# Two mixture-of-experts layers: batch 0's attention ahead of batch 1's, and the slot table in two parts

## The edit

- Attention, layer 0: the queues of TensorE, VectorE, ScalarE and GpSimd are reordered so that groups 0 and 1 go on to their outputs, statistics and routing ahead of most of groups 2 and 3. PSUM banks are dealt out anew, and two scratch tiles (SQ, OTM) get memory of their own, no longer inside the buffer of the rows to be scattered.
- Table: dve_early computes rows and experts of the first nine tiles from batch 0's counts; dve_table computes the other 30. SyncE and TensorE load the entries into registers in lots (9, 10, 10, 10) rather than one by one, and SyncE issues the eight padding writes after the nine early loads, not between them.
- Experts: the up matrices are copied into four staging buffers rather than two, the first four copies ahead of dve_route of batch 1 (layer 0) or of dve_table (layer 1); in layer 0 the weighting moves from VectorE to ScalarE; 12 output buffers instead of 8.
- GpSimd, layer 0: the root (pool_rstd) for group 2 stands behind 8 scatters and that for group 3 behind 12; before, both stood behind 4. In layer 1 dve_early moves ahead of the recurrences of groups 2 and 3.

```diff
-NXS, NYS = 13, 8
+NXS, NYS, NWS = 13, 12, 4
+LOTS = [(0, EARLY)] + [(j, min(j + 10, SLOT_TILES)) for j in range(EARLY, SLOT_TILES, 10)]
...
-            for j in range(EARLY):
-                load(j)
-                if j < EXPERTS:
-                    if j == 0:
-                        sp.wait_ge(s[f"padrow_{l}"], 1)
-                    row = sp.value_load(CNTI[0:1, l, 0, j:j + 1], min_val=j * REG, max_val=j * REG + TOKENS)
-                    sp.dma_start(slots_d[l][bass.ds(row, P), :], PAD[:, :]).then_inc(s[f"pads_{l}"], 16)
-            sp.wait_ge(s[f"scat1_{l}"], 16 * BT * TOP)
-            sp.wait_ge(s[f"pads_{l}"], 16 * EXPERTS)
-            for j in range(EARLY, SLOT_TILES):
-                load(j)
+            for i, (first, end) in enumerate(LOTS):
+                if i == 0:
+                    sp.wait_ge(s[f"rows0_{l}"], 1)
+                    sp.wait_ge(s[f"scat0_{l}"], 16 * BT * TOP)
+                elif i == 1:
+                    pads()
+                    sp.wait_ge(s[f"rows1_{l}"], 1)
+                    sp.wait_ge(s[f"scat1_{l}"], 16 * BT * TOP)
+                    sp.wait_ge(s[f"pads_{l}"], 16 * EXPERTS)
+                sp.load(held[0:end - first], TBL[0:1, l, 0, first:end])
+                for j in range(first, end):
+                    load(j, held[j - first])
...
-            for g in range(GROUPS):
-                pool_rstd(pool, 0, g)
-            pool.wait_ge(s["bias"], 1)
-            for g in range(GROUPS):
...
+            pool_rstd(pool, 0, 0)
+            pool_rstd(pool, 0, 1)
+            pool.wait_ge(s["bias"], 1)
+            biased(0)
+            pool_rstd(pool, 0, 2)
+            biased(1)
+            pool_rstd(pool, 0, 3)
+            biased(2)
+            biased(3)
             pool_rstd(pool, 1, 0)
             pool_rstd(pool, 1, 1)
...
-            pool_scatter(pool, 0, 0, range(0, 2))
+            pool_scatter(pool, 0, 0, range(0, 4))
             pool_rstd(pool, 1, 2)
+            pool_scatter(pool, 0, 0, range(4, 6))
             pool_rstd(pool, 1, 3)
-            pool_scatter(pool, 0, 0, range(2, BT))
+            pool_scatter(pool, 0, 0, range(6, BT))
             pool_scatter(pool, 0, 1, range(BT))
...
             turn(0)
             turn(1)
             project(0)
+            project_v(0)
+            project(1)
+            project_v(1)
+            kv_sum(0)
             turn(2)
-            project(1)
-            kv_sum(0)
-            turn(3)
             project(2)
             kv_sum(1)
+            turn(3)
+            attend(0)
+            project_v(2)
+            attend(1)
             project(3)
-            attend(0)
-            attend(1)
-            kv_sum(2)
             turn_out(0)
             turn_out(1)
+            project_v(3)
+            output(0)
+            kv_sum(2)
+            output(1)
             kv_sum(3)
-            output(0)
-            output(1)
+            pe_turn(pe, 0, 0)
+            pe_turn(pe, 0, 1)
             attend(2)
+            pe_logits(pe, 0, 0)
             attend(3)
+            pe_rank(pe, 0, 0)
             turn_out(2)
             turn_out(3)
-            pe_turn(pe, 0, 0)
-            pe_turn(pe, 0, 1)
-            pe_logits(pe, 0, 0)
             output(2)
-            pe_rank(pe, 0, 0)
             output(3)
...
+            link(V.tensor_tensor(steps, past, SDIF[:, l, 0:ns].unsqueeze(1).to_broadcast(full), ALU.mult))
+            link(V.tensor_reduce(TR[:, 0, 0:EARLY], steps, AX.X, ALU.add))
+            V.scalar_tensor_tensor(TBL[:, l, 0, 0:EARLY], JIDX[:, 0:EARLY], float(P), TR[:, 0, 0:EARLY],
+                                   ALU.mult, ALU.add).then_inc(s[f"rows0_{l}"], 1)
+            with nc.allow_low_precision(reason="whole numbers below 2**24: exact"):
+                V.tensor_reduce(TBL[:, l, 1, 0:EARLY], past, AX.X, ALU.add).then_inc(s[f"table0_{l}"], 1)
...
             kv_block(0)
             attended(0)
             attended(1)
+            features(2)
+            projected(0)
+            stats_in(1, 0, "x1a", 1)
             features(3)
-            kv_block(1)
-            projected(0)
             projected(1)
...
             stats_in(1, 1, "x1a", 2)
-            attended(2)
-            attended(3)
             ln_norm(v, 1, 0, xrow, pbrow)
             ln_norm(v, 1, 1, xrow, pbrow)
+            kv_block(1)
+            attended(2)
             dve_route(v, 0, 0, chain)
             dve_weights(v, 0, 0, chain)
             dve_slots(v, 0, 0, chain)
+            attended(3)
+            dve_early(v, 0, chain)
             projected(2)
+            stats_in(1, 2, "x1a", 3)
             projected(3)
-            stats_in(1, 2, "x1a", 3)
             stats_in(1, 3, "x1a", 4)
-            dve_early(v, 0, chain)
             ln_norm(v, 1, 2, xrow, pbrow)
             ln_norm(v, 1, 3, xrow, pbrow)
+            for j in range(NWS):
+                stage(j)
             dve_route(v, 0, 1, chain)
             dve_weights(v, 0, 1, chain)
             dve_slots(v, 0, 1, chain)
             dve_table(v, 0, chain)
-            dve_ffn(v, 0)
+            for j in range(NWS, SLOT_TILES):
+                stage(j)
...
             dve_slots(v, 1, 0, chain)
+            dve_early(v, 1, chain)
             recurrence(2)
             recurrence(3)
```

More of the change, by code:

```diff
@@ L156, in two_layers @@
         XT = [sb(f"XT{i}", [P, P]) for i in range(2)]
-        WS = [sb(f"WS{i}", [P, HID0]) for i in range(2)]
+        WS = [sb(f"WS{i}", [P, HID0]) for i in range(NWS)]
         H = [sb(f"H{i}", [P, HID0]) for i in range(2)]
@@ L164, in two_layers @@
         Q, K = BQ[:, 0], BQ[:, 1]
[L166 to L172, removed]
+        v_bank = [bank[3], bank[7], bank[3], bank[2]]
+        num_bank = [bank[6], bank[7], bank[3], bank[4]]
+        den_bank = [bank[0], bank[1], bank[2], bank[5]]
+        turn_bank = [[bank[0], bank[1], bank[2], bank[5]], [bank[0], bank[1]] * 2]
+        logit_bank = [[bank[6], bank[6]], [bank[2], bank[3]]]
+        rank_bank = [[bank[7], bank[7]], [bank[7], bank[7]]]
         s = {}
         names = """x0 x1 x2 x3 wqkv wproj small wawx const dest w0 w1 dumped out
-          xnT_ps xnT q k v rq rk q2 k2 q3 k3 s3 r3 vr kv kvb
-          num rden ot oT_ps o proj xb x1a bias_ps bias wk bd rsc alam
-          t3_ps t3 r_ps i_ps r i e t2 sq at msq ix bt yscan yT xc""".split()
+          xnT_ps xnT q k v rq rk q2 k2 q3 k3 vr kv kvb
+          num ot oT_ps o proj xb x1a bias_ps bias wk bd rsc alam
+          t3_ps t3 r_ps i_ps r i e t2 sq ix yscan yT xc stats aggr chain""".split()
         for n in names:
             s[n] = sem("s_" + n)
-        for n in ["stats", "aggr", "ve", "rstd", "norm", "xt_ps", "xt", "staged", "up", "gel", "gated", "y", "ys"]:
+        for n in [f"{n}{ln}" for n in ("ve", "rstd", "norm") for ln in range(4)]:
+            s[n] = sem("s_" + n)
+        for n in ["xt_ps", "xt", "staged", "up", "gel", "gated", "y", "ys"]:
             s[n] = sem("s_" + n)
@@ L186, in two_layers @@
         for l in range(2):
-            for n in """nT_ps nT logit_ps lg exps ex sel rank_ps slot row copy scat0 scat1 rows padrow pads table
-              mse rms sum half
-              yl0 yl1 yl2 yl3 res chain""".split():
+            for n in """nT_ps nT logit_ps lg exps ex sel rank_ps slot row copy scat0 scat1 rows0 rows1 padrow pads table0 table1
+              mse rms sum
+              yl0 yl1 yl2 yl3 res""".split():
                 s[f"{n}_{l}"] = sem(f"s_{n}_{l}")
@@ L205, in sp_ffn, with load @@
             B = l * SLOT_TILES
-            sp.wait_ge(s[f"rows_{l}"], 1)
-            sp.wait_ge(s[f"scat0_{l}"], 16 * BT * TOP)
-            def load(j):
+            held = [sp.alloc_register(f"row{u}_{l}") for u in range(HELD)]
+            def load(j, reg):
                 a = B + j
-                row = sp.value_load(TBL[0:1, l, 0, j:j + 1], min_val=0, max_val=XROWS - P)
+                row = sp.snap(reg, min_val=0, max_val=XROWS - P)
                 if a >= NXS:
@@ L451, in act_ffn @@
                 gelu(a)
-                if l == 1 and a > B:
+                if a > B:
                     weigh(a - 1)
-            if l == 1:
-                weigh(B + SLOT_TILES - 1)
+            weigh(B + SLOT_TILES - 1)
         @block.scalar
@@ L487, in attention_out @@
                 act.wait_ge(s["oT_ps"], g + 1)
-                act_copy(act, O[:, g // 2, 1 + (g % 2) * GT:1 + (g % 2 + 1) * GT], v_bank[g][:, :],
+                act_copy(act, O[:, g // 2, 1 + (g % 2) * GT:1 + (g % 2 + 1) * GT], den_bank[g][:, :],
                          "o")
             turned(0)
[L491 to L494, removed]
+            turned(1)
+            squares(0)
+            squares(1)
+            turned(2)
+            squares(2)
+            turned(3)
             attention_out(0)
             attention_out(1)
-            attention_out(2)
-            attention_out(3)
+            squares(3)
             act_turned(act, 0, 0)
@@ L502, in _ @@
             act_exps(act, 0, 0)
```

(128 more changed lines are left out.)

192 lines of the change are left out of this document (74 added, 118 removed).

## The program it belongs to

```python
x = x + attn0(layernorm(x))      # [2, 1024, 128], 16 heads; linear attention, conv over 3 tokens, projection
x = x + moe0(layernorm(x))       # router 128 -> 8 experts, top 2, gelu(x @ w1[e]) @ w2[e], hidden 512
x = x + attn1(layernorm(x))      # gated linear recurrence along the sequence
x = x + moe1(layernorm(x))       # top 2 of 8, (gelu(x @ g0[e]) * (x @ g1[e])) @ lin[e], hidden 256

# attn0, per head: q, k = relu, + eps, normalized to sum 1, cubed, normalized again
kv  = einsum('bhnd,bhne->bhde', k, v)            # over all the tokens of a batch
out = einsum('bhnd,bhde->bhne', q, kv) / einsum('bhnd,bhd->bhn', q, k.sum(2))
# attn1: y[t] = at[t] * y[t-1] + bt[t]
```

## Baseline

| | us |
|---|---|
| median of 3 runs (range) | 356.32 (354.92 to 358.51) |
| the profiled execution, its own time | 357.25 |
| its span | 355.5 |
| busy: TensorE / VectorE / ScalarE / GpSimd | 232.1 / 193.0 / 121.1 / 182.1 |
| TensorE busy from 117 to 176 us (layer 0's slot tiles) | 59.00 of 59 |
| TensorE busy from 283 to 333 us (layer 1's slot tiles) | 47.77 of 50 |
| TensorE busy from 80 to 100 us | 5.61 of 20 |
| GpSimd busy from 80 to 100 us | 15.13 of 20 |

### One profiled run, no edit

The page is one execution under the profiler, slowest core; times in us unless marked ns, Lnnn a source line. Parts: engine busy times, 40 slices in busy tenths (PEclk is TensorE's granted clock), DMA queues, the critical chain, the costliest instruction groups (busy, mean ns, idle before and its releaser), DMA issues.

```text
span 355.5 us, 6521 instructions
## 1 busy us (share of the span) xinstructions
PE 232.1 (65%) x1648; PEld 210.4 (59%) x1648; DVE 193.0 (54%) x657; ACT 121.1 (34%) x269; POOL 182.1 (51%) x205
## 2 busy tenths in 40 slices
PE   2859698744088999999901846326209799999200
PEld 1647697734078999999901323315208699999100
DVE  3687626846613334344317997893863355565040
ACT  1436103021033444444500549303103466666100
POOL 5151002187777754554525506068777777766320
PEclk9988988965579999999965768555556999999755
DMA  7999000011254333221044000000124543331291
GB/s 210 145 398 358 1 2 0 3 46 52 61 120 107 97 93 83 65 66 32 24 115 122 3 0 0 0 31 30 52 74 105 113 111 103 93 89 43 59 259 38
DMA packets 35829, 30.25 MB, mean 85 GB/s; under 512 B 5038, under 2 KB 31930, under 8 KB 35794
## 3 DMA queue, kind: packets, MB, share of 16 engines
q1 hardware_dynamic: 30672, 21.16, 22.9%
q0 software_dynamic: 4544, 8.47, 7.4%
q10 hardware_dynamic: 578, 0.21, 0.3%
HBM read 18.18 MB, written 12.55 MB: 86 GB/s over the span
## 4 chain that ended last, share of the span: by engine, by line
PE 31%; issue 18%; POOL 13%; DVE 13%; SPq 9%; DMA 8%; ACT 4%; POOLq 1%; DVEq 0%; ACTq 0%
PE bank L619 8%; PE bank L629 8%; POOL expert_out L295 8%; POOL slots L287 4%; PE bank L581 3%; PE bank L564 3%; DMA BQ<-expert_out 3%; SPq L211 2%; SPq L220 2%; SPq L221 2%; SPq L214 2%; PE bank L725 2%; DVE XN L823 2%; DMA XS<-slots 2%; POOL RSTD L270 1%
## 5 line engine op out<-in xcount | busy, mean ns | idle before, releaser
L295 POOL DMA_INDIRECT expert_out<-YS,XS x78 | 77.6, 995 | 44.7 <-DVE YS L1001 25.9
L619 PE MATMUL bank<-XT,WS 128*128 128x128 f32 x624 | 86.2, 283 | 0.0
L287 POOL DMA_INDIRECT slots<-PBF,SL x64 | 65.2, 1018 | 38.8 <-DVE SL L897 20.6
L619 PEld LDWEIGHTS bank<-XT,WS 128*128 128x128 f32 x624 | 79.1, 199 | 0.8 <-DVE WS L995 0.6
L629 PE MATMUL bank<-W,H 128*128 x468 | 65.6, 277 | 0.6 <-DVE H L1007 0.6
L629 PEld LDWEIGHTS bank<-W,H 128*128 128x128 f32 x468 | 59.0, 193 | 0.8 <-issue 0.8
L995 DVE COPY WS<-W 128x512 f32 x78 | 35.2, 451 | 35.2 <-issue 27.7
L270 POOL TENSOR_TENSOR RSTD<-VE,NEGHALF 128x4 f32<-128x4 f32 x16 | 16.8, 1056 | 55.4 <-DVE VE L818 55.4
L612 PE MATMUL bank<-IDENT,XS 128*128 128x128 f32 x78 | 23.2, 297 | 27.1 <-DMA XS<-slots 27.1
L404 ACT ACTIVATE XT<-bank 128x128 f32<-128x128 f32 x78 | 21.3, 273 | 44.9 <-PE bank L612 44.8
L435 ACT ACTIVATE H<-bank 128x512 f32<-128x512 f32 x39 | 23.3, 597 | 25.6 <-PE bank L619 25.6
(11 more groups left out here) (175 smaller groups left out, 342.7 us busy)
## 6 DMA issues: line engine op xcount, KB each, us to landing
W<-in_wpack SPq DMA_DIRECT2D x14, 512.0 KB, 11.2
XS<-slots SPq DMA_DIRECT2D x78, 65.0 KB, 2.0
BQ<-expert_out SPq DMA_DIRECT2D x16, 256.0 KB, 4.9
slots<-PAD SPq DMA_DIRECT2D x32, 65.0 KB, 4.3
expert_out<-YS,XS POOLq DMA_INDIRECT x78, 2.3
X<-in_x SPq DMA_DIRECT2D x4, 256.0 KB, 5.3
slots<-PBF,SL POOLq DMA_INDIRECT x64, 2.4
out<-X SPq DMA_DIRECT2D x4, 256.0 KB, 2.4
```

Source lines behind the costliest of these rows:

```text
L287: nc.gpsimd.indirect_dma_start(slots_d[l][:, :], bass.IndirectOffsetOnAxis(SL[:, l, t, k:k + 1], 0), PB[:, k, t, :], None, bounds_check=XR ...
L295: nc.gpsimd.indirect_dma_start(ys_d[l][:, :], bass.IndirectOffsetOnAxis(XS[a % NXS][:, CH:CH + 1].bitcast(i32), 0), YS[a % NYS][:, :], Non ...
L619: last = nc.tensor.matmul(bank[2 + a % 3][:, ks], WS[a % 2][:, ks], XT[a % 2][:, :], start=True, stop=True)
```

## Measured

The kernel now needs 2.2% more time.

| | before | after |
|---|---|---|
| median, us (range, 4 runs each) | 355.62 (354.55 to 358.51) | 362.86 (360.25 to 364.74) |
| profiled execution, its own time | 357.25 | 362.40 |
| its span | 355.5 | 360.6 |

The kernel became slower: ratio 1.0225, 95% interval 1.0179 to 1.027. By the ratio that is 8.0 us, between the medians 7.2; the forecast was 355.0 (348.0 to 359.5).

The account below looks back on a forecast made before the run. The prediction took GpSimd and its queue order to bound the kernel before the change. Layer 0's -1 and layer 1's about +0.5 summed to -0.5 us; with something for a quicker batch 0 it said 355.0 us, range 348.0 to 359.5.

Parts of the forecast that it names:

- The step that failed: Layer 0's experts: loads without padding writes between them bring the ninth product to about 117 us from 118.2; layer 0: -1.
- TensorE's own pace: Expert loops from the tenth tile: 1.45 us per tile, 1.9 in layer 0, sets the end and stays untouched.
- the dispatch: GpSimd, layer 0: group 3's root done at 81, batch 1's rows near 92.4, scatters end near 113, against 112.2.
- The clock after the gap: Layer 1, tenth tile: TensorE, idle some 6 us, may restart at 1.92 us for eight passes, not 1.06: about +0.5 us.
- Batch 0's 6 us: Layer 0: without waits for groups 2 and 3, batch 0's first scatter starts near 63.5 us, 6 earlier.
- the strongest way to the other side: Batch 0's rows by 59 us, dispatch ends near 108, layer 1's clock warm: about 350 us; chance of faster 0.34.

## Afterwards

### Why the prediction was wrong

- **The main cause, which the prediction left out.** The change reads the table into registers in lots of ten. One lot on SyncE takes 2.2 us (a single read 0.27), and the second lot stands in its queue behind the wait for batch 1's scatters, so both expert loops get their tenth tile about 2 us later than with single reads (118.84 against 116.95 us, 285.89 against 283.36); further lots on VectorE and TensorE stop the loops. With single reads put back the changed kernel went from a ratio of 1.0225 to 1.0045, 6.4 of 8 us. With SyncE's lots alone put into the kernel before, it took 1.0112 times its time. With just that second lot of each layer moved ahead of the wait, 3.6 us came back. The prediction named the lots nowhere in its sum: the diff showed fewer and larger loads, no row had a price for one, and it was taken as free.
- **The step that failed, as it was put:** loads without the padding writes between them bring the ninth product to about 117 us from 118.2, and TensorE's own pace sets the rest. That took the tenth load to follow the dispatch at once. The scatters landed at 114.37, the read took until 116.64, the load went out at 116.82, and the tenth transpose, for which the ninth product waits, came at 118.84; the product began at 119.32. In layer 1 the tenth transpose was put near 284 and came at 285.89.
- **The clock after the gap.** The prediction allowed +0.5 us for it in layer 1 and nothing in layer 0. There TensorE's work on the early tiles ended at 109.6, it stood idle for 9.2 us, and the granted clock was 0.50 from 114 to 122 us. With filler products in the gap the clock stayed up, and the eleventh transpose came 1.1 us sooner in that layer and 1.0 in layer 1; the whole kernel gained only about 1 us from them (361.73 against 362.86, intervals overlapping), as a lot on TensorE itself took back what layer 1 had gained. With single reads, which is nearer to what the prediction had in mind, the early tiles of layer 1 ended at 277.1 and TensorE stood idle for 6.2 us, as forecast (277 and some 6); but the next two tiles then took 2.7 us more than at the full clock, not 0.5, and in layer 0 2.3.
- **The steady loops: from the tenth tile on "TensorE's own pace" was to set the end, "untouched".** That was wrong too. Between the eleventh and the last transpose the changed kernel lost another 0.9 us in layer 0 (3.2 less 2.3) and 2.3 us in layer 1 (5.4 less 3.1). In layer 1 TensorE waited 1.01 us for a gating product queued behind a lot on VectorE and 1.05 us behind a lot of its own, in layer 0 0.69 us behind a lot of its own. With single reads the spacing in layer 1 was 1.45 us throughout, once the clock was back.
- **What was right: the dispatch.** First scatter forecast at 63.5, came at 62.97; root for group 3 done at 81, was at 80.3; batch 1's rows 92.4, came at 91.96; dispatch end 113, came at 113.0. Batch 0's 6 us do not reach batch 1, which cannot be ranked without group 3's root. Its input is ready at 75.5, 2.8 us later than before the change (72.7), and it then waits another 3.7 us behind scatters: even without that wait batch 1's rows would have come no sooner than before, at about 88.2 (an estimate from the same 11.7 us from the root to the rows; before the change 88.3). That explains why the change gains nothing there, not why it loses: with the root behind ten scatters the kernel took 362.43 us, which cannot be told from the changed kernel. Part of the agreement is luck. Batch 0's normalization was 5 us earlier than forecast (46.4 against 51.5), and from there to the first scatter it took 16.6 us, not 12: group 2's attention now stands in TensorE's queue ahead of batch 0's logits and takes 3.4 us, at a granted clock of 0.50, and the logits take 3.56 us where they took 2.25.
- **What was behind the strongest way to the other side:** that an earlier dispatch and a warm clock are worth several microseconds (350 us). The direction was right, once the lots are gone: single reads, the earlier root and filler products gave 351.75 us, ratio 0.99. But that kernel has filler products, which the change did not; with single reads alone the change still lost 1.6 us, so the order of batches and the split table have not been shown to gain by themselves.
- **Open:** of the 3.2 us that layer 0's experts lost in the profiled execution, 2.2 do not reach layer 1's first scatter (233.75 against 232.72). The last return scatter of layer 0 starts 3.2 us later (182.61 against 179.40), GpSimd's first sum of the outputs loaded back only 1.6 (190.69 against 189.05). Whether that belongs to the change or to one execution was not tried. The price of ScalarE's weighting in layer 0, of the four staging buffers and of the twelve output buffers was not measured by itself; with single reads alone 1.6 us of the loss remain for all of them with the clock. How the 2.8 us that single reads give back beyond the moved lot divide between VectorE's lots and TensorE's was not tried either.

### What to carry to other kernels

A bulk read of a table into registers costs less than its single reads together (here 2.15 us for ten on SyncE, against ten times 0.27), but it is indivisible: put it ahead of the wait whose end it would follow, or read one entry per tile where the queue has slack. After such a change, look at what an engine's queue does between the semaphore that ends last and the instruction that it releases; this time is in the queue's rows and not in any busy time. And work that is done early but runs dry before the rest arrives lets TensorE's clock fall, so it returns part of its gain.

### What the runs showed of the hardware

- A read of nine or ten table entries from SBUF into registers took 2.15 us on SyncE, 2.22 on VectorE and 2.38 on TensorE in the median, a single one 0.27 to 0.30.
- The lots come in two kinds. Of the 24 in the changed kernel, 17 took 1.92 to 2.54 us and seven 0.97 to 1.16. The table is one row of 156 entries of four bytes: 39 rows and 39 experts for each layer. The seven short lots begin at entries 0, 48, 68 and 136, the 17 long ones at 9, 19, 29, 39, 58, 78, 87, 97, 107, 117, 126 and 146. So every lot that begins at a multiple of four entries (16 bytes) was short, and no other; the kernel with filler products has the same seven. The two reads of eight counts, which also begin at such a place, took 0.53 and 0.65 us. A lot laid out to begin there might cost half; no run moved one, so this stays an inference.
- TensorE kept the upper level of its clock over a gap of 2.5 us, with work up to it, and lost it in one of 3.7 us (both in the kernel before with SyncE's lots). It also lost it in one of 3.4 us (layer 1 of the changed kernel with the second lot moved), which followed a stop of 1.1 us by less than 1 us. After gaps of about 9 us at the same place of two programs, the lower level lasted for one tile's passes in one (then 1.06 us) and for two in the other (1.92 both), so an arrival 1.6 us earlier was worth 0.4 us two tiles on.
